# Graph network on one core: two tiles share a turned column block in gated edges and logits, projections on row halves, far tiles behind the table

**Profile.** How to read it: one execution, slowest core, us unless ns; L and a number is a source line. 1 busy time by engine, 2 the same in 40 slices (tenths; PEclk the granted TensorE clock), 3 DMA queues, 4 the chain that set the end, 5 groups by cost and what they waited for, 6 DMA issues and landing times. The chain is left out here.

```text
span 5462.8 us, 120612 instructions
## 1 busy us (share of the span) xinstructions
PE 3884.5 (71%) x29713; PEld 2835.0 (52%) x29713; DVE 3368.0 (62%) x7116; ACT 2808.3 (51%) x7326; POOL 3290.9 (60%) x3339
## 2 busy tenths in 40 slices
PE   1079986588834999957987599999399893144464
PEld 1067775466623666635763266666277552033342
DVE  6657779578884333347879743332688899633366
ACT  1168886455564555536862145554288325633337
POOL 3577763577715555516869865554288687677710
PEclk6599997799967999978999899999699997555575
DMA  8677655555556555522334455455033333522224
GB/s 179 176 166 175 175 146 135 133 124 127 126 154 163 121 121 120 120 68 81 120 100 102 102 130 119 120 121 126 27 121 121 91 92 99 134 53 52 52 58 148
DMA packets 1204360, 641.85 MB, mean 117 GB/s; under 512 B 626113, under 2 KB 1138301, under 8 KB 1202458
## 3 DMA queue, kind: packets, MB, share of 16 engines
q1 hardware_dynamic: 1046716, 520.97, 35.6%
q0 software_dynamic: 63360, 65.01, 7.1%
q10 hardware_dynamic: 94148, 54.44, 3.4%
HBM read 379.93 MB, written 259.57 MB: 117 GB/s over the span
## 5 line engine op out<-in xcount | busy, mean ns | idle before, releaser
L1033 PE MATMUL part_e<-split_e,hot_e 128*128 128x128 f32 x2352 | 421.1, 335 | 482.2 <-DVE split_e L1005 454.1
L2151 DVE COPY zT_l<-zTp_l 128x512 f32<-128x512 f32 x196 | 135.5, 692 | 896.1 <-PE alp_l L2069 646.5
L1033 PEld LDWEIGHTS part_e<-split_e,hot_e 128*128 128x128 f32 x2352 | 373.5, 239 | 535.3 <-issue 501.0
L2126 ACT ACTIVATE leak_l<-tp_l,bcat 128x512 f32<-128x512 f32 x588 | 379.3, 686 | 423.4 <-PE tp_l L2081 397.6
L1197 POOL DMA_INDIRECT z_l<-h_d,src_i x392 | 385.3, 983 | 285.5 <-PE zTp_l L1238 189.3
L1197 POOL DMA_INDIRECT z_l<-g_d,src_i x392 | 384.9, 982 | 285.0 <-PE zTp_l L1238 188.8
L987 ACT ACTIVATE hot_e<-iota_n,rel 128x128 f32<-128x128 f32 x980 | 318.2, 392 | 334.7 <-PE part_e L1033 295.2
L2131 ACT ACTIVATE leak_l<-tp_l,bcat 128x256 f32<-128x256 f32 x784 | 307.6, 475 | 347.1 <-PE tp_l L2088 347.1
L1197 POOL DMA_INDIRECT z_e<-h_d,src_i x392 | 395.4, 1009 | 119.6 <-issue 106.5
L1333 POOL DMA_INDIRECT z_e<-h_d,row_of_e x392 | 391.5, 999 | 124.7 <-issue 115.9
L1810 POOL DMA_INDIRECT z_e<-h_d,src_i x392 | 371.5, 948 | 133.7 <-issue 118.3
(11 more groups left out here) (425 smaller groups left out, 10627.0 us busy)
## 6 DMA issues: line engine op xcount, KB each, us to landing
m_d<-m_m SPq DMA_DIRECT2D x196, 256.0 KB
h_d<-h SPq DMA_DIRECT2D x56, 448.0 KB, 3.5
relb_e<-rel_d SPq DMA_DIRECT2D x196, 128.0 KB
near_e<-h_d SPq DMA_DIRECT2D x392, 64.0 KB
m_d<-m_e ACTq DMA_DIRECT2D x196, 128.0 KB
near_e<-g_d SPq DMA_DIRECT2D x392, 64.0 KB
relb_l<-rel_d SPq DMA_DIRECT2D x196, 128.0 KB, 3.4
near_l<-h_d SPq DMA_DIRECT2D x392, 64.0 KB
```

Source lines behind the costliest of these rows:

```text
L1033: mm = self.nc.tensor.matmul(part, self.hots[u % self.deep][:, t, :], self.split[u % 2][:, t, :, :], start=True, stop=True)
L2126: nc.scalar.activation(leak[u % 2][:, q, :], tp[q][:, :], ACT.Relu, bias=bcat[:, 0, q:q + 1], scale=1.0 - SLOPE).then_inc(leak_ready, 1)
```

**Timings so far.**

| What | us |
|---|---|
| Median of 3 runs (5461.36 to 5465.61) | 5462.28 |
| The profiled execution's span | 5462.8 |
| TensorE busy in 300 to 785 us, in the gated edges | 445.08 of 485 |
| TensorE busy in 1710 to 2362 us, first logits stage | 651.55 of 652 |
| TensorE busy in 3160 to 3834 us, second logits stage | 665.16 of 674 |
| VectorE, ScalarE, GpSimd busy in 1710 to 2362 us | 223.06, 330.32, 370.14 |
| TensorE's granted clock in 1710 to 2362 us | 1.00 of full speed |

**Computes.**

```
x += L0(h): z = [h[dst], h[src], edge_attr]; sum over dst of sigmoid(z Wf + bf) * softplus(z Ws + bs) * gate, + h
x += L1(h): m = relu([h[src], h[dst], e] W1 + b1) W2 + b2; sum over dst
x += L2(h): twice a GATv2 layer with 5 heads (self loops added), then a linear layer:
            alpha = att . leaky_relu(xl[src] + xr[dst]); softmax over dst; sum of a * xl[src]; mean over heads
x += L3(h): degree-scaled sum of h[src] over dst, linear, batch norm, elu, + h
```

**Modification.** A gathered tile is now [edges, 64] of source rows alone. Two tiles lie side by side, and one transpose turns both into a column block (even tile on rows 0 to 63, odd tile on 64 to 127); the destination products write a second pair of column blocks. So the turned block is [even | odd tile by rows] x [source | destination by columns], and every projection is done on row halves, source and destination accumulated: eight slots of two products each, for an even and an odd tile. The contraction's rows are ordered anew, so logits go out in eight stores, five from ScalarE's queue and three from SyncE's. ScalarE evicts five [128 x 512] pieces in place of three and four halves, and waits twice a block. Far tiles: their destination rows are gathered, two tiles a turn, and stored twice behind the destination table; the tile's first row points there, and its window offsets are the edge numbers. `rest_d`, its per-block loads, the zero fills and the class of the plain edges (`NearTerms`) go; all three stages use `NearRows`.

```
 setup
+  first_row = clipped + wide_one * ((TILES + 1) * P + FAR_ROWS * (far_upto - 1) - clipped)
+  ahead     = ahead + wide * (p - ahead)
 node_pass, sync
-  if g % (G // FILLS) == G // FILLS - 1:
-      fill(g // (G // FILLS))          # rest_d and the rows behind h_d <- blank
 NearRows (gated edges, logits; now plain edges too, in place of NearTerms)
   fetch_rest:
-  for k in range(RING):
+  for k in range(FAR_RING):
...
-      indirect_dma_start(out=rest[k], in_=table[0:(TILES + 1) * P, :], left[k])
+      indirect_dma_start(out=rest[k], in_=dest[0:(TILES + 1) * P, :], left[k])
   store_rest:
-      sp.wait_ge(self.masked[k], i)
-      sp.dma_start(S["rest_d"][:, ds(a[k], 1), :], self.rest[k])
+      sp.wait_ge(self.rest_in[k], 16 * i)
+      for half in range(2):
+          sp.dma_start(self.dest[ds(i * (FAR_RING * FAR_ROWS) + (TILES + 1 + half) * P + (k - FAR_RING) * FAR_ROWS, P), :], self.rest[k])
   gather:
-      out=self.z[n % RINGS][:, t, SIDES[t % 2]], in_=self.table
+      out=self.z[n % RINGS][:, t, :], in_=self.source
   load:
-      sp.dma_start(self.z[k] ... [:, :, C:3 * C], self.S["rest_d"][:, ds(n * BLK, BLK), :] ...)
   turn:
       pe.wait_ge(gathered[k], ...)
-      self.arrived(pe, u, i)
-      pe.wait_ge(self.hotT_ready, n + 1)
-      for t in range(r, r + step):
-          matmul(zTp[:, t * P:(t + 1) * P], self.z[k][:, t, :], ident, is_transpose=True)
+      for r in range(2):
+          matmul(zTp[:, r * P:(r + 1) * P], self.z[k][:, 2 * r:2 * r + 2, :], ident, is_transpose=True)
+      self.arrived(pe, u, i)
+      pe.wait_ge(self.hotT_ready, n + 1)
       for w in range(WIN):
           for t in ...:
-              matmul(zTp[SIDES[1 - t % 2], t * P:(t + 1) * P], near[k][:, t, w, :], hotT[u % 2][:, w, cols])
+              matmul(zTp[SIDES[t % 2], (2 + t // 2) * P:(3 + t // 2) * P], near[k][:, t, w, :], hotT[u % 2][:, w, t * P:(t + 1) * P])
 plain_edges, gpsimd
-  near.fetch_far(pool)
-  near.gather(pool, gathered)           # waits for far_done: all joined rows stored
+  near.fetch_rest(pool)
+  near.gather(pool, gathered)
 gated_edges, project
-  for t in range(BLK):
-      matmul(pre[k][:, t % 2, t // 2, :], zT[k][:, t * P:(t + 1) * P], S[("w0", "w0s")[t % 2]])
+  for part, weights in enumerate((("w0", "w0s"), ("w0s", "w0"))):
+      for t in range(BLK):
+          rows, q = SIDES[t % 2], 2 * part + t // 2
+          matmul(pre[k][:, t % 2, t // 2, :], zT[k][rows, q * P:(q + 1) * P], S[weights[t % 2]][rows, :])
 attention_logits
+SLOTS = ((0, True, 0, True), (0, False, 0, False), (1, True, 1, True), (1, False, 1, False),
+         (2, True, 4, False), (2, False, 2, True), (3, False, 2, False), (4, False, 3, False))
+  def project(n, k):
+      pe.wait_ge(zT_ready, n + 1)
+      for at, pair in enumerate(SLOTS):
+          if at == 0: need(pe, leak_ready, NQ * (n - 1) + 2)
+          if at == 4: need(pe, leak_ready, NQ * n)
+          if at == 7: pe.wait_ge(odd_last, n + 1)
+          for odd in range(2):
+              q, from_source = pair[2 * odd:2 * odd + 2]
+              rows, (bank, cols) = SIDES[odd], out_of(q, odd)
+              left = wcat if odd != from_source else wswap
+              mm = matmul(tp[:, bank, cols], left[rows, q, :], zT[k][rows, HALVES[not from_source]], start=(from_source or q > 2), stop=True)
+          if at == 4: mm.then_inc(odd_last, 1)
+          if at in (3, 7): mm.then_inc(t_ready, 1)
   contract:
-      for side, left in enumerate((acat[:, NQ, :], aswap)):
-          matmul(by_side(alp)[strip(3), side], left, by_side(zT[k])[:, side])
+      for part, left in enumerate((asrc, adst)):
+          matmul(alp[strip(3), HALVES[0]], left, zT[k][:, HALVES[part]])
   tensor body:
       turn(n, u, i)
-      project_whole(n - 1, (u + 1) % 2)
+      project(n - 1, (u + 1) % 2)
       contract(n - 2, u % 2)
-      project_halves(n - 1, (u + 1) % 2)
   scalar body:
-      store_logits(n - 2, u % 2)                        # six stores
...
-      activation(leak[:, q, :], tp[q]) for q in 0..2; then four [128 x 256] activations for q = 3, 4
+      for q in range(NQ):
+          if q in (0, 2): act.wait_ge(t_ready, 2 * n + q // 2 + 1)
+          activation(leak[k][:, q, :] as [p, s, x], of two row halves in tp, Relu)
+      store_strips(act, n - 2, k, ACT_STRIPS)           # five stores
   sync:
-      two stores hsT_d <- zT, one for each half of the rows
+      one store hsT_d <- zT[k][:, 0:2 * P]
+      store_strips(sp, n - 3, (u + 1) % 2, SP_STRIPS)   # three stores
```

More of the change, by code:

```diff
@@ L65 @@
 W_EARLY = 70
-FILLS = 7
+FAR_RING = 2
+FAR_ROWS = 2 * P
 BIG = 1.0e30
@@ L135, in dram @@
             return nc.dram_tensor(name, shape, dt, kind="Internal").ap()
[L137 to L138 removed]
+        h_d = dram("h_d", ((TILES + 1) * P + EXTRA * FAR_ROWS, C))
+        g_d = dram("g_d", ((TILES + 1) * P + EXTRA * FAR_ROWS, C))
         m_d = dram("m_d", (P, TILES * MOVED))
@@ L502, in _ @@
                 chain(nc.vector.tensor_tensor(ahead[:, :], dstf[:, :], turned[0][:, :], ALU.subtract))
+                chain(nc.vector.tensor_scalar(row_no[:, :], S["iota_p"][:, 0:1], 1.0 / WIN, None, ALU.mult))
+                chain(nc.vector.tensor_scalar(clipped[:, :], ahead[:, :], -1.0, row_no[:, 0:1], ALU.mult, ALU.add))
+                chain(nc.vector.tensor_tensor(clipped[:, :], clipped[:, :], turned[2][:, :], ALU.mult))
+                chain(nc.vector.tensor_tensor(ahead[:, :], ahead[:, :], clipped[:, :], ALU.add))
                 dve.sem_inc(s_rel, 1)
@@ L526, in _ @@
                 nc.tensor.matmul(turned[0][:, :], ones[0:1, :], clipped[0:1, :], start=True, stop=True)
+                nc.tensor.matmul(turned[2][:, :], ones[0:1, :], wide_one[:, :], start=True, stop=True)
                 pe.wait_ge(s_need, 3)
@@ L771, in _ @@
             def _(sp):
[L772 to L777, removed]
                 def load_weights(g):
@@ L1118, with __init__ @@
 class NearRows:
-    def __init__(self, nc, S, ctx, name, table, z, z_used):
+    def __init__(self, nc, S, ctx, name, source, dest, z, z_used):
         self.nc, self.S, self.z, self.z_used = nc, S, z, z_used
-        self.table = table
+        self.source, self.dest = source, dest
         def sb(n, shape, count, dt=F32):
@@ L1130, in __init__ @@
         self.near, self.relb, self.hotT = sb("near", [P, BLK, WIN, C], RINGS), sb("relb", [P, BLK * P], RINGS, BF16), sb("hotT", [P, WIN, BLK * P], 2)
-        self.left, self.far = sb("left", [P, 1], RING, I32), sb("far", [P, 1], RING)
-        self.rest = [self.hotT[0][:, 0, k * C:(k + 1) * C] for k in range(RING)]
-        self.spare = sb("spare", [P, 1], RING)
+        self.left = sb("left", [P, 1], FAR_RING, I32)
+        self.rest = [self.hotT[0][:, 0, k * C:(k + 1) * C] for k in range(FAR_RING)]
+        self.spare = sb("spare", [P, 1], FAR_RING)
         self.near_in = [ctx.sem(f"near_in_{name}_{k}") for k in range(RINGS)]
@@ L1144, in turns, with take_numbers, body @@
         return n
[L1146 to L1149, removed]
+    def take_numbers(self, dve):
+        def body(i):
+            a = self.nc.values_load_multi_w_load_instructions(self.S["far_i"][0:1, ds(i * FAR_RING - FAR_RING, FAR_RING)], engines=(dve.engine,),
+                                                              min_val=0, max_val=TILES - 1,
+                                                              skip_runtime_bounds_check_because="setup makes these numbers out of clamped tiles")[1]
+            for k in range(FAR_RING):
+                self.nc.vector.tensor_copy(self.left[k][:, :], self.S["dst_i"][:, ds(a[k], 1)]).then_inc(self.left_ready[k], 1)
+            for k in range(FAR_RING):
+                dve.wait_ge(self.left_ready[k], i)
+                dve.wait_ge(self.asked[k], i)
+                dve.wait_ge(self.rest_in[k], 16 * i)
+        self.turns(dve, body)
@@ L1151, in fetch_rest @@
     def fetch_rest(self, pool):
         def body(i):
-            for k in range(RING):
-                pool.wait_ge(self.left_ready[k], 2 * i)
-                pool.wait_ge(self.rest_out[k], 16 * i)
+            for k in range(FAR_RING):
+                pool.wait_ge(self.left_ready[k], i)
+                pool.wait_ge(self.rest_out[k], 32 * i)
                 self.nc.gpsimd.tensor_tensor(self.spare[k][:, :], self.S["iota_p"][:, 0:1], self.S["iota_p"][:, 0:1], ALU.add).then_inc(self.asked[k], 1)
-                self.nc.gpsimd.indirect_dma_start(out=self.rest[k], out_offset=None, in_=self.table[0:(TILES + 1) * P, :],
+                self.nc.gpsimd.indirect_dma_start(out=self.rest[k], out_offset=None, in_=self.dest[0:(TILES + 1) * P, :],
@@ L1158, in body, with store_rest @@
                                                   in_offset=bass.IndirectOffsetOnAxis(ap=self.left[k][:, 0:1], axis=0)).then_inc(self.rest_in[k], 16)
         self.turns(pool, body)
-    def mask_rest(self, dve):
+    def store_rest(self, sp):
+        for k in range(FAR_RING):
+            sp.sem_inc(self.rest_out[k], 32)
         def body(i):
```

(163 more changed lines are left out.)

189 lines of the change are left out of this document (44 added, 145 removed).

**Outcome.** Change in run time: -2.2%.

The changed kernel takes 5343.66 us (median of 4 runs, 5341.75 to 5345.12), the kernel before 5461.82 us in the same comparison: the ratio is 0.9779, 95% interval 0.9766 to 0.9793. So 118 us go. The profiled executions are 5462.8 and 5340.0 us long; that difference, 122.8 us, is spread over the stages as follows. The marks are starts of instructions in the two traces.

A forecast was written before the change was run, and what follows sets the result against it. The prediction took TensorE to bound the two logits stages, where the change acts most. Its terms, 92 + 20 + 12 + 4 = 128 us, were cut to 118, giving 5344 us, range 5275 to 5410.

The forecast's parts named there:

- the logits: Two logits stages: TensorE paces them; two transposes and one restart fewer in each of 196 blocks give 92 us.
- the start: Start of the kernel: without zero fills ahead of the weights or pacing the node pass, 20 us go.
- The 10 us held back for new waits: Whole kernel: the terms sum to 128 us, of which 118 were kept, as part may turn into new waits.
- The gain of a block: Logits block of four tiles: about 0.3 us from two transposes and 0.2 from one restart, put at 0.47 us.
- eight slots save no product: Logits projections: a slot of two half-row products lasts as long as one whole product; only one restart saved, about 0.2 us.
- the way to a slower end: Logits: TensorE waits for the 0.69 us copy and ScalarE's two lumps; 1.1 us a block, 216 us back, about 5550 us.
- fills queued ahead of the weights: Start: reason given for the late splitting of the weights on VectorE, at 251.37 us after 25.10 us idle.
- The prelude of the plain edges: Before GpSimd's first gather in the plain edges: two far gathers of eight stay, no 5.41 us store wait; 12 us.
- The gated edges: Gated edges: TensorE is not full and GpSimd's gathers pace, so fewer transposes give little, 4 us.

**Why the prediction was right, and which of its terms were not.**

The change made the kernel 118 us faster, as forecast (5344 us forecast, 5343.66 measured). The main cause is in the two attention logits stages: TensorE paces them, and its work on a block of four tiles went from 6.90 to 6.48 us, which gave 67 of the 122.8 us between the traces. That the forecast hit the time to the microsecond is luck. Two terms of its sum were off, and in opposite directions: the logits gave 67 us in place of 92, the start 34 in place of 20. The 10 us held back for new waits, and some 8 us gained in stretches for which nothing was forecast (5.0 between the two logits stages, 2.3 behind them), made up the rest. No run looked at those 8 us.

**Main cause, the logits: the mechanism holds, the size does not.** It was said that TensorE paces these stages and that two transposes and one restart fewer in each of 196 blocks give 92 us. TensorE is busy in 50.00 of 50 us after the change too. With the two transposes doubled again, 45 us came back; with the projections cut in two sections again, without another product, 35 us; a load of 128 KB a block put back, with 128 GB/s in place of 108, left the gathers' stretch in the first stage at 632.2 us (632.1 in the changed kernel), so lighter DMA traffic is not the cause. The block went from 6.90 to 6.48 us in the traces: transposes 0.59 to 0.36, projections 3.86 to 3.65, the rest as it was.

The term was mis-sized in three ways.
- The gain of a block was put at 0.47 us. From the sixth to the last but one copy of the turned block it is (626.86 - 589.75) / 91 = 0.41 us: 11 us less over 182 blocks. Two transposes cost 0.23 us, not 0.3. The forecast had taken the four at 0.66 us, the length of their record; from start to start they took 0.59, and the two that are left still take 0.36.
- The first blocks of each stage, some 14 in all, gained nothing: from the first to the sixth copy of the turned block it is 33.8 us in both kernels in the first stage (33.4 before and 34.0 after in the second). In the first stage the changed kernel is 0.7 us behind by the third copy (12.59 us from the first, 11.89 before). Its second block still ran at half clock (granted 0.52 in 1662 to 1664 us): its 16 destination products have a record of 1.83 us, where the second block before had 1.12 (0.85 in 1711 to 1713 us). Then VectorE, which computes the softmax masks between its copies, two scans of 4.4 us among them, keeps TensorE waiting 1.50 us for a one-hot matrix. The kernel before waited 0.45 us there and otherwise kept its 6.9 us a block. Together 7 us less.
- Near the end of each stage VectorE's stall behind the early softmax loads grew from 11.8 us to 15.7 us in the first one and from 12.4 to 13.5 in the second, TensorE's behind it from 6.2 to 12.4 and from 6.7 to 10.2. The stretch from there to the last logits grew by 3.4 and 3.6 us: 7 us less. It was the store of the turned block that waited there before, and now it is the stores of logits that the change moved to SyncE's queue, behind those loads. This was read from the traces and not tried by a run.

So 2 x 91 x 0.41 - 7 = 67 us.

**The projections.** A slot is a pair of products on 64 rows each, for an even and an odd tile. That eight slots save no product over six whole ones and two slots was right: six slots took 2.79 us, as six whole products had. What they save is a change of section. The waits between slots cost nothing visible: the slots follow each other at 0.43 us across them. One change of product shape more, in contrast, cost 0.21 us; the other four in a block were not tried. The Trainium skill's page "TensorEngine Tiling (Array Packing)", section Tiling Modes, names a reason: changing the tiling mode, unlike changing the tile, drains TensorE. By that rule the merged section is one drain fewer, and the trace agrees, with 0.21 us for it. That the time goes into a drain no run here shows.

**The copy of the turned block and ScalarE's two lumps.** That these would turn into new waits, 216 us at the worst, was named as the way to a slower end. It did not come: the copy is done 0.4 us before the projections need it, and ScalarE waits for TensorE (286.6 us in 1700 to 2250 us) and not the other way round. The profile does put a gap of 0.33 us ahead of each contraction down to ScalarE, but the piece that the contraction at 1907.84 us needs had been done at 1903.33, and the same gap of 0.33 us is in the kernel before.

**The start.** The fills were forecast at 20 us. Put back alone they cost 32 us, and the first gather of the gated edges went from 250.2 back to 282.0 us (284.1 in the kernel before). The estimate had one figure for VectorE's idle time ahead of the splitting of the weights and for the fills' pacing of the node pass. The idle time alone fell by 17.3 us (25.10 to 7.78), so it was the pacing that was sized too small. VectorE lost 17.9 us in the node pass waiting for the stores of `h`, so its last piece was 15.4 us later (225.18 against 209.74 us). The splitting then began another 16 us later (251.37 - 220.12 = 31 us in all). The forecast's reason for that, fills queued ahead of the weights, is not what ended this wait: the last weights were issued at 237.50 us, ahead of the last fills (238.14 and 239.08 us). Behind those fills was the last store of `h`, issued at 240.54 us (215.37 in the changed kernel). SyncE waited another 6.8 us for it after the issue, where it now waits 3.0, and no engine passes the end of the node pass before that store has landed. The Trainium skill's page "DMA: Bandwidth & Descriptors", section Queues, rings and completion order, says that each DMA engine takes a queue's descriptors in the order of its ring; the trace agrees: 19 MB of zeros that nobody was in a hurry for delayed the stores of `h` issued behind them on the same queue.

**The plain and the gated edges.** The prelude of the plain edges was forecast at 12 us, from two gathers in place of eight and no wait for the joined rows. From the far rows' start to the first gather it went from 16.1 to 3.3 us, 12.8 us: right in cause and size. The gated edges were forecast at 4 us, because GpSimd's gathers pace them. From the first gather to the last turn they took 518.0 us before and take 516.8 now. So their spared transposes became waiting: in 300 to 760 us TensorE's waits grew from 32.7 us, mostly for VectorE, to 53.5, of which 50.7 are for gathers.

**What to carry over.**

Count the changes of product shape on TensorE as well as the products: in a stage that TensorE paces, merging two sections of one shape was worth as much (0.21 us a block) as leaving out two of four transposes (0.23). A gain per block counts only in the blocks that the sped-up engine paces; look at the first and the last blocks of the stage, where other work is put in. A bulk transfer that nobody waits for is not free when urgent ones are queued behind it, and a store moved to another queue inherits what is ahead of it there; this last is read from the traces alone.

**What the runs showed of the hardware.**

After the 12.4 us stall at the end of the logits TensorE came back at half clock: the granted clock was 1.00 in 2286 to 2290 us and 0.50 in 2302.7 to 2305, that is 1.2 in place of 2.4 GHz, so the first 512-column products there have records of 1.07 us where they have 0.63 in a running block. It was 0.90 in the next 3 us and 1.00 after that.

```profile
2286.00:2290.00 4.00, 4.00 (x44) 3.34 (x39) 0.10 (x1) 1.26 (x2) 0.00 (x0) 1.00 0.74 171
2290.00:2302.50 12.50, 0.23 (x4) 0.00 (x0) 0.73 (x1) 1.84 (x3) 0.00 (x0) 0.72 0.62 137
2302.70:2305.00 2.30, 2.30 (x18) 0.98 (x18) 0.00 (x0) 0.00 (x0) 0.00 (x0) 0.50 0.04 10
```

The kernel before shows the same behind its own stall (0.50 in 2385 to 2390 us), so this is part of what that stall costs in both, beside the waiting itself.
